# A two-layer windowed-attention feed-forward stage, written as one program for all engines

## The edit

The four functions are replaced by classes whose methods give each engine's instructions for one part; `ffn` puts them into a single block in which each engine runs both layers from end to end. Tiles and banks are allotted once and shared by parts, and semaphores stand for what the barriers held apart. The loads of a part are issued while an earlier part runs. Scaling of the rotation tables and the casts of the mask go to GpSimd. The layer norm of the gated unit is computed in two halves of 8 tiles: counts and moments of the first half stand among the last window tiles, and the second half after the first gate. The order of the last window tiles on TensorE is interleaved with the first transposes and products of the gated unit. The last layer adds straight into the residual. The core of the diff:

```diff
...
+class FfnStart:
...
+    def gpsimd_late(self, pool, ident):
+        t, filled = self.t, self.filled
+        pool.memset(t.kT[:, :, 0:FF_WIN], 0.0).then_inc(filled, 1)
+        pool.memset(t.v_own[:, :, :, FF_HD:FF_HD + 1], 1.0).then_inc(filled, 1)
+        pool.wait_ge(filled, 2)
+        pool.memset(t.v_prev[0:FF_WIN, 0], 0.0).then_inc(filled, 1)
+        pool.wait_ge(filled, 3)
+        pool.wait_ge(self.mask_loaded, 16)
+        pool.tensor_copy(t.maskb[:], t.mask.rearrange("p k (o n) -> p k o n", o=1).to_broadcast(
+            [P, 2, FF_HEADS // 2, P])).then_inc(self.cast, 1)
+        pool.tensor_copy(t.identb[:], ident[:]).then_inc(self.cast, 1)
...
+class FfnQkv:
...
+    def scale_rot(self, pool):
+        rot, srow, half = self.t.rot, self.t.srow, self.HALF
+        pool.wait_ge(self.start.scales_loaded, 64)
+        pool.wait_ge(self.rot_loaded, 16)
+        for i in range(2):
+            row = srow[:, self.layer, i, :].rearrange("p (o e) -> p o e", o=1)
+            pool.tensor_tensor(rot[:, i, 0], rot[:, i, 0], row.to_broadcast([P, QT, FF_HD]), ALU.mult).then_inc(self.table_ready, 1)
+            for a, b in ((0, half), (half, 0)):
+                sinrow = row[:, :, b:b + half].to_broadcast([P, QT, half])
+                pool.tensor_tensor(rot[:, i, 1, :, a:a + half], rot[:, i, 1, :, a:a + half], sinrow,
+                                   ALU.mult).then_inc(self.table_ready, 1)
...
+    def tensor(self, pe):
+        w = self.t.w
+        self.turn_h(pe, 0)
+        pe.wait_ge(self.w_loaded, 16)
+        pe.wait_ge(self.h_zero, 1)
+        if self.prev is not None:
+            pe.wait_ge(self.prev.added, NCH)
+        for t in range(NT):
+            own = self.hT[:, t * P:(t + 1) * P]
+            if t % 4 == 0:
+                pe.wait_ge(self.h_kept, 2 * (t // 4) + 2)
+            since(pe, self.products, 3 * (t - 1))
+            since(pe, self.squared, t - 1)
+            for i in range(2):
+                mm = pe.matmul(self.slots[:, t % 2, i, :], own, w[:, i * FF_INNER:(i + 1) * FF_INNER], start=True, stop=True)
+            mm.then_inc(self.qk_done, 1)
+            since(pe, self.v_kept, t)
+            pe.matmul(self.vp, own, w[:, 2 * FF_INNER:], start=True, stop=True).then_inc(self.v_done, 1)
+            if t % 4 == 1 and t // 4 + 1 < NCH:
+                self.turn_h(pe, t // 4 + 1)
+            if t >= 3:
+                self.turn(pe, t - 3)
...
+class FfnWindows:
...
+    def store_h(self, sp, c):
+        u, h = self.t.u, self.t.h
+        if c == 0:
+            sp.wait_ge(self.h_clear, 1)
+        sp.wait_ge(self.added, 4 * c + 4)
+        lo, end = 4 * c, 4 * c + 4
+        sp.dma_start(h[1:P, lo:end, 64:D], u[0:P - 1, lo:end, 64:D]).then_inc(self.h_stored, 16)
+        last = end if end % QT else end - 1
+        sp.dma_start(h[0:1, lo + 1:last + 1, 64:D], u[P - 1:P, lo:last, 64:D]).then_inc(self.h_stored, 16)
...
+    def tensor(self, pe):
+        qkv = self.qkv
+        self.score(pe, 0)
+        for t in range(NT - 3, NT):
+            qkv.turn(pe, t)
+        for t in range(1, NT):
+            self.score(pe, t)
+            if t >= 2:
+                self.times_v(pe, t - 2)
+            self.turn(pe, t - 1)
+            if t >= 3:
+                self.turn_o(pe, t - 3)
+            if t >= 4:
+                self.project(pe, t - 4)
...
+    def scalar(self, act, glu):
+        qkv = self.qkv
+        qkv.keep(act, NT - 2)
+        self.exp(act, 0)
+        qkv.keep(act, NT - 1)
+        for t in range(1, NT):
+            if t == NT - 1:
+                glu.root(act, 0)
+            self.exp(act, t)
+            self.keep(act, t - 1)
+            if t >= 3:
+                self.keep_o(act, t - 3)
...
+    def vector(self, dve, glu):
+        for t in range(NT):
+            self.largest(dve, t)
+            if t == NT - 1:
+                glu.invert(dve, 0)
+            self.lessen(dve, t)
+            if t == NT - 1:
+                glu.apply(dve, 0)
+            if t >= 2:
+                self.normalise(dve, t - 2)
+            if t >= 4:
+                self.add(dve, t - 4)
+            if t in (10, 14):
+                glu.count(dve, (t - 10) // 4)
+            if t == NT - 2:
+                glu.moments_of(dve, 0)
...
+N_ON_GP = (5, 6, 7)
+class FfnGlu:
...
+    def bias(self, pool, c):
+        u, x = self.t.u[:, 4 * c:4 * c + 4, :], self.x[:, 4 * c:4 * c + 4, :]
+        pool.wait_ge(self.win.h_stored, 32 * NCH if c == NCH - 1 else 32 * (c + 1))
+        pool.wait_ge(self.win.h_copied, 4 * (c + 1))
+        if c == 0:
+            pool.wait_ge(self.loaded, 16 * 11)
+        b2v = self.t.b2[:].rearrange("p (o n) -> p o n", o=1).to_broadcast([P, 4, D])
+        pool.tensor_tensor(u, u, b2v, ALU.add).then_inc(self.biased, 1)
+        if self.last:
+            pool.wait_ge(self.biased, c + 1)
+            pool.tensor_tensor(x, x, u, ALU.add).then_inc(self.joined, 1)
...
+    def gpsimd(self, pool, half):
+        pool.wait_ge(self.rstd_ready, half + 1)
+        for t in N_ON_GP:
+            self.normalise(pool, 8 * half + t, self.normed_p)
...
+    def count(self, dve, c):
+        dve.wait_ge(self.win.h_stored, 32 * (c + 1))
+        dve.wait_ge(self.win.h_copied, 4 * (c + 1))
+        for t in range(4 * c, 4 * c + 4):
+            dve.bn_stats(self.stats[:, t, :], self.t.h[:, t, :]).then_inc(self.counted, 1)
...
+    def root(self, act, half):
+        act.wait_ge(self.moments, 7 * half + 7)
+        ssq = self.ssq[:, 8 * half:8 * half + 8]
+        act.activation(ssq, ssq, ACT.Sqrt).then_inc(self.std_ready, 1)
...
+    def turn(self, pe, c):
+        half, second = c // 2, c % 2
+        on_gp = 8 - len(N_ON_GP)
+        pe.wait_ge(self.normed_v, on_gp * half + (on_gp if second else 4))
+        if second:
+            pe.wait_ge(self.normed_p, len(N_ON_GP) * (half + 1))
+        if c == 0:
+            pe.wait_ge(self.win.lessened, 2 * NT)
+        if c >= 2:
+            pe.wait_ge(self.n_kept, c)
+            pe.wait_ge(self.win.added, NT)
+        for j in range(4):
+            mm = pe.transpose(self.n_bank[c][:, j * P:(j + 1) * P], self.t.h[:, 4 * c + j, :], self.ident[:])
+        mm.then_inc(self.n_turned, 1)
...
+    def tensor(self, pe):
+        win = self.win
+        win.times_v(pe, NT - 2)
+        win.turn(pe, NT - 1)
+        win.turn_o(pe, NT - 3)
+        win.project(pe, NT - 4)
+        self.turn(pe, 0)
+        win.times_v(pe, NT - 1)
+        win.turn_o(pe, NT - 2)
+        win.project(pe, NT - 3)
+        self.turn(pe, 1)
+        self.up(pe, 0, 0)
+        win.turn_o(pe, NT - 1)
+        win.project(pe, NT - 2)
+        self.up(pe, 0, 1)
+        win.project(pe, NT - 1)
+        self.up(pe, 0, 2)
+        for c in range(1, NCH):
+            for j in range(3):
+                self.up(pe, c, j)
+            if c + 1 < NCH:
+                self.turn(pe, c + 1)
+            self.down(pe, c - 1)
+        self.down(pe, NCH - 1)
...
+    def scalar(self, act):
+        win = self.win
+        win.keep(act, NT - 1)
+        win.keep_o(act, NT - 3)
+        self.keep(act, 0)
+        win.keep_o(act, NT - 2)
+        self.keep(act, 1)
+        win.keep_o(act, NT - 1)
+        for c in range(NCH):
+            for j in range(3):
+                self.gelu(act, c, j)
+            if c == 0:
+                self.root(act, 1)
+            elif c + 1 < NCH:
+                self.keep(act, c + 1)
...
+    def vector(self, dve):
+        win = self.win
+        win.normalise(dve, NT - 2)
+        win.add(dve, NT - 4)
+        win.normalise(dve, NT - 1)
+        win.add(dve, NT - 3)
+        self.count(dve, 2)
+        win.add(dve, NT - 2)
+        win.add(dve, NT - 1)
+        self.gate(dve, 0, 0)
+        self.count(dve, 3)
+        self.moments_of(dve, 1)
+        self.gate(dve, 0, 1)
+        self.gate(dve, 0, 2)
+        self.invert(dve, 1)
+        self.apply(dve, 1)
+        for c in range(1, NCH):
+            for j in range(3):
+                self.gate(dve, c, j)
+            self.add(dve, c - 1)
+        self.add(dve, NCH - 1)
+    ident = cst["ident"]
+        tiles = FfnTiles(st)
+        start = FfnStart(st, x, tiles, d)
+        stats = (start.ln.stats, start.ln.mean, start.ln.diff, start.ln.ssq, start.ln.rstd)
+        qkvs, wins, glus = [], [], []
+        for layer in range(FF_DEPTH):
+            qkvs.append(FfnQkv(st, tiles, d, layer, ident, start))
+            wins.append(FfnWindows(st, tiles, layer, ident, start, qkvs[-1]))
+            glus.append(FfnGlu(st, tiles, d, layer, ident, wins[-1], stats, x))
+            qkvs[-1].link(glus[-2] if layer else None)
+        layers = tuple(zip(qkvs, wins, glus))
+            @block.sync
+            def _(sp):
+                qkvs[0].load_w(sp)
+                qkvs[0].load_rot(sp)
+                start.sync(sp)
+                start.sync_late(sp)
+                for layer, (qkv, win, glu) in enumerate(layers):
+                    if layer >= 1:
```

(174 more changed lines are left out.)

741 lines of the change are left out of this document (430 added, 311 removed).

## The program it belongs to

```python
def _layer(x, wqkv, qs, ksc, wo, lg, lb, w1, b1, w2, b2):
    h = shift_token(x)                  # second half of the features one token later
    q, k, v = jnp.split(h @ wqkv, 3, axis=-1)       # 8 heads of 64
    q, k = l2norm(q) * qs, l2norm(k) * ksc
    q, k = rotary_xpos(q, k)
    o = local_attention(q, k, v)        # windows of 64, own and previous window
    x = x + o @ wo
    h = shift_token(x)
    h = (h - h.mean(-1)) / jnp.sqrt(h.var(-1) + 1e-05) * lg + lb
    a, g = jnp.split(h @ w1 + b1, 2, axis=-1)       # 341 each
    return x + (a * jax.nn.gelu(g, approximate=False)) @ w2 + b2

# the feed-forward block: x = x + (two layers of _layer)(layernorm(x))
```

## Where the time went without the edit

| what | us |
| --- | --- |
| median of 3 runs (lowest to highest) | 3176.82 (3174.72 to 3178.22) |
| the profiled execution | 3160.18 |
| its span | 3158.5 |

### Its profile

How to read it: one execution, slowest core, us unless ns; L and a number is a source line. 1 busy time by engine, 2 the same in 40 slices (tenths; PEclk the granted TensorE clock), 3 DMA queues, 4 the chain that set the end, 5 groups by cost and what they waited for, 6 DMA issues and landing times. The chain is left out here.

```text
span 3158.5 us, 60245 instructions
## 1 busy us (share of the span) xinstructions
PE 2455.4 (78%) x20734; PEld 1552.3 (49%) x20734; DVE 2087.4 (66%) x3493; ACT 1548.1 (49%) x2590; POOL 890.9 (28%) x1311
## 2 busy tenths in 40 slices
PE   3699999999767777758679678647888888866667
PEld 1466676666535545537547437422332333334454
DVE  4688888888786576568696396456566556644554
ACT  1466666666444344338554254223444444443443
POOL 1443434343262153100070170112222222221220
PEclk7799999999888898879899898876777777878889
DMA  8566666666220011000120120041111111100000
GB/s 201 133 145 143 147 144 144 149 143 148 55 70 15 14 45 25 14 4 1 32 53 6 26 53 5 14 176 37 41 40 40 40 34 37 40 15 5 12 8 21
DMA packets 248665, 195.74 MB, mean 62 GB/s; under 512 B 60884, under 2 KB 213993, under 8 KB 246473
## 3 DMA queue, kind: packets, MB, share of 16 engines
q1 hardware_dynamic: 247976, 192.70, 24.5%
q10 hardware_dynamic: 544, 1.08, 0.3%
HBM read 112.69 MB, written 62.01 MB: 55 GB/s over the span
## 5 line engine op out<-in xcount | busy, mean ns | idle before, releaser
L2338 ACT ACTIVATE dh_probT<-dh_tt 128x1024 f32<-128x1024 f32 x288 | 291.5, 1028 | 369.2 <-PE dh_tt L2110 369.2
L772 DVE TENSOR_REDUCE ah_negmax<-ah_scores 128x1 f32<-128x1024 f32 x256 | 313.5, 1225 | 8.8
L2271 DVE TENSOR_REDUCE dh_tile_max<-dh_sa 128x8 f32<-128x1024 f32 x192 | 234.7, 1222 | 110.9 <-PE dh_sa L2075 110.5
L817 ACT ACTIVATE ah_prob<-ah_scores,ah_negmax 128x1024 f32<-128x1024 f32 x256 | 284.6, 1112 | 18.5 <-DVE ah_negmax L772 13.8
L669 PE MATMUL ah_turned<-ident_s,ah_prob 128*128 128x128 f32 x2048 | 273.9, 277 | 8.1 <-DVE ah_probT L757 7.6
L801 ACT ACTIVATE ah_probT<-ah_turned 128x512 f32<-128x512 f32 x256 | 153.7, 600 | 220.9 <-PE ah_turned L669 220.9
L847 POOL TENSOR_TENSOR ah_far<-ah_masks,ah_raw 128x512 f32<-128x512 f32 x128 | 134.3, 1049 | 404.4 <-ACT ah_raw L807 399.5
L669 PEld LDWEIGHTS ah_turned<-ident_s,ah_prob 128*128 128x128 f32 x2048 | 232.4, 146 | 23.0 <-issue 16.4
L2139 PE MATMUL dh_outp<-dh_probT,dh_v 128*32 128x512 f32 (+3 forms) x1536 | 236.8, 661 | 3.3 <-ACT dh_outT L2343 2.5
L757 DVE COPY ah_probT<-ah_turned 128x512 f32<-128x512 f32 x256 | 175.4, 685 | 30.1 <-PE ah_turned L669 30.0
L2271 DVE TENSOR_REDUCE dh_tile_max<-dh_sb 128x4 f32<-128x512 f32 x192 | 132.0, 688 | 91.9 <-PE dh_sb L2075 91.9
(11 more groups left out here) (500 smaller groups left out, 6022.1 us busy)
## 6 DMA issues: line engine op xcount, KB each, us to landing
aa_win<-ah_band SPq DMA_DIRECT2D x128, 256.0 KB, 4.2
ah_pwin<-aa_win SPq DMA_DIRECT2D x128, 192.0 KB, 3.3
ah_cwin<-aa_win SPq DMA_DIRECT2D x128, 192.0 KB, 3.6
ffn0a_v_prev<-ffn0a_v_own SPq DMA_DIRECT2D x14, 520.0 KB, 4.6
ffn1a_v_prev<-ffn1a_v_own SPq DMA_DIRECT2D x14, 520.0 KB, 4.4
dh_q_s<-df_qh SPq DMA_DIRECT2D x64, 96.0 KB
dh_k_s<-df_kh SPq DMA_DIRECT2D x64, 96.0 KB
dh_q_t<-df_qh SPq DMA_DIRECT2D x64, 96.0 KB, 2.4
```

The source lines that it names most:

```text
L772: dve.tensor_reduce(negmax[:, s % 2:s % 2 + 1], row, AX.X, ALU.max, negate=True).then_inc(max_ready, 1)
L817: act.activation(prob[:, s % 2, :], scores[:, s % 2, :, :].rearrange("p b c -> p (b c)"), ACT.Exp, bias=negmax[:, s % 2:s % 2 + 1], accum_ ...
L2271: dve.tensor_reduce(dst, src, AX.X, ALU.max).then_inc(s_max, 1)
L2338: act.activation(probT[:, j], tt[:, (TS * par + j) % 2], ACT.Exp).then_inc(exp_done, 1)
```

## Timing with the edit

New time over old: 0.9638, so faster.

| | kernel before | changed kernel |
| --- | --- | --- |
| median, us (4 runs each) | 3175.86 (3174.72 to 3178.22) | 3059.47 (3057.83 to 3064.45) |
| ratio, 95% interval | | 0.9638 (0.9625 to 0.9651) |
| profiled execution: time, span, us | 3160.18, 3158.5 | 3064.45, 3062.7 |
| first feed-forward block, us | 491.4 | 434.1 |
| second feed-forward block, us | 491.2 | 436.1 |

The medians differ by 116.4 us. The two blocks, from the first statistics of their norm to those of the next stage, lost 57.3 and 55.1 us, 112.4 together. The two spans differ by 95.8 us only: in the profiled execution of the changed kernel the first attention, which the change doesn't touch, ended 16 us later (first block at 888.96 us, before at 872.93). The profiled execution of the kernel before lies 15.7 us under the median of its own runs, so it is the odd one of the two.

What follows compares the result with a forecast made beforehand. VectorE bounds the projection, TensorE the windows and gates; the change acts on gaps between them. Per block 18 + 30 + 15 = 63 us, less 5, is 58; twice, 3176.8 - 116 = 3061 us, between 3030 and 3095.

Steps and rivals of the forecast that it cites:

- start of the block: At the block's first start: gains less than other borders, since tables, weights and scales arrive together; 3 us.
- projection to windows, 2 layers: Of 12 us between VectorE's last product and first score reduction, 9 us go, as scores need only first turned tiles; twice.
- windows to gated unit, 2 layers: Of 24.7 us from last window addition to first gate, 15 us go, as half the norm moves beside the windows; twice.
- first layer to second: Of 14.3 us from last addition to next layer's first product, 9 us go with the barrier and scales' load; once.
- end of the block: The final addition to the residual and its barrier give 3 us.
- taken off for table changes and statistics among the windows: 5 us per block subtracted for ScalarE's table changes and statistics among the window tiles, leaving 58 per block.
- The way to a slower end: VectorE and GpSimd waits on shifted stores stretch 64 window tiles by 2 us each: 128 us back, 3189 us.

## Review

### Why the prediction was right in its time, with two terms that missed

The prediction was 3061 us, and 3059.47 were measured. It said that the stages keep their pace and that the gaps between them shrink, by 58 us in each of the two feed-forward blocks; the blocks shrank by 57.3 and 55.1 us in the traces. Term by term, as means per block:

| step of the prediction | foreseen, us | measured, us |
| --- | --- | --- |
| start of the block | 3 | 7.2, and 1.1 in the projection behind it |
| projection to windows, 2 layers | 18 | 17.3 at the second tile |
| windows to gated unit, 2 layers | 30 | 27.2 |
| first layer to second | 9 | 9.9 |
| end of the block | 3 | 2.5 |
| taken off for table changes and statistics among the windows | -5 | -8.2 in the tail, -0.8 in the other stretches |
| sum | 58 | 56.2 |

**Main cause of the measured gain.** Each engine now starts a part's work while the part ahead is still running: of the 112.4 us that the two feed-forward blocks lost (from 982.6 to 870.2 us; the medians differ by 116.4), 73.8 returned when the old order at the borders and barriers at all ten of them were put back. Taken back alone, the first scores behind the projection's last transposes cost 23.2 us, and the gated unit's norm in one piece behind the windows 19.8. If these two add, the ten barriers held the other 30.8 us, some 3 us each. Read border by border in the traces, against a kernel with the same order and no barrier, it was 2.7 us from projection to windows, 4.0 from windows to gated unit and 2.7 between the layers, so the size doesn't hang on the sum. How much of it is the barrier itself and how much is lost overlap isn't shown.

The kernel with barriers was still 38.6 us faster in the blocks than the kernel before: 14.7 us at the starts of the two blocks, 14.5 between the layers, 5.0 at the ends, 2.3 in the projections of the first layers, 3.2 at the windows' starts, and 1.0 lost behind the windows. Loads ahead, table scaling on GpSimd and the direct addition to the residual were not tried one by one, so these 38.6 us are placed, not divided by cause.

**Where the mechanism was right.** The gap from projection to windows didn't close fully because the last transposes still stand ahead of the second tile: the first maximum followed VectorE's last product by 1.3 us and the second came 9.1 us later, so that 8.7 us of that gap were gained where 9 were foreseen. The second half of the norm did wait for the last shifted store behind the first gate, 8.69 us of idle VectorE in its timeline. VectorE can't pass that wait: with six ready gates put ahead of it, the wait fell to 2.03 us and the blocks took 8.3 us less. The Trainium skill, PSUM — Partial Sum Buffer, section Engine vs sequencer instructions, says that the queues of ScalarE, VectorE and GpSimdE are strictly first in, first out; the trace agrees, as the gates ran ahead of the wait only where the program has them ahead of it.

**The start was mis-sized.** The prediction took 3 us, since tables, weights and scales arrive together. VectorE still waited 6.17 us for the table that GpSimd scales; but before, it waited 5.0 us for the scales, scaled the table itself, and waited 5.4 us more for the first projection, all one after another. From the block's first statistics to the first product it took 21.3 us before and 14.3 after, 7.2 us less on average over the two blocks.

**What was taken off was too small.** The prediction took off 5 us per block for table changes and for statistics among the window tiles, and it did not think of the new order on TensorE. From the last maximum to the last window addition 18.0 us passed on average instead of 13.9. Three things stand in that stretch: two table loads of 1.28 us ahead of the last exponential, the norm's first half on VectorE, and the gated unit's first products ahead of the last projection. With the window tiles finished before any of those products, and the third chunk counted behind the last additions, the stretch took 15.1 us; with the norm's first half taken out as well, 13.9. So of the 4.1 us per layer 2.9 are the early transposes and products with the third count, and 1.2 the root and the first half of the norm.

The first of these two runs made the blocks 18.3 us shorter than the change did and the kernel, by the two ratios, 0.65% faster than it. So the early work stood in the way of the store that the second half of the norm waits for: 11.7 of the 18.3 us are the tail. Another 6.3 us lie behind the wait for that store. In the changed kernel TensorE stood idle there for 7.9 us and ran its next products at a granted clock of 0.53, 2.08 us for two of them (first layer); with the early products moved into the wait it stood idle for 2.8 us, and the same two took 1.13 us at 1.00.

**Luck in the total.** The two misses nearly cancelled: per block 5.3 us too little were foreseen for the start and the projection behind it, and 4.0 too little were taken off. The borders from windows to gated unit gave 2.8 us less than foreseen. The blocks gained 112.4 us instead of 116, and 4.0 us that the traces place nowhere, and no term covers, brought the median within 2 us of the forecast. That the time was met so closely is luck; that the gaps pay and by about how much is not.

**The way to a slower end** did not come: window tiles kept their pace, with 68.0 us from the second maximum to the last against 67.6 before, as means of four layers.

### What to carry to other kernels

Joining stages pays for what stands at the border: count, for each border, the drain and fill that overlap, what a barrier adds (some 3 us here) and the loads that move ahead; here all three were of like size. When the next stage's first work is put among the last tiles of a stage, ask first whether those tiles feed a store or a transfer that something later waits for; if so, they go first, and the new work fills the wait, which here also went with a higher clock of TensorE behind it (1.00 instead of 0.53 in the first layer). A gap ends when its second tile starts, not its first.

### What the runs showed of the hardware

TensorE's clock falls at the border even without a barrier. In the changed kernel eight transposes took 1.06 us, and 1.94 us after 3.65 us of idle TensorE; the stretch from 972.7 to 983.1 us shows a granted clock of 0.52, near the 1.2 GHz level, between stretches at 1.00. In TensorE's timeline (start, us, operation, idle before):

```profile
970.44 1.06 PE L1136 MATMUL ffn_banks<-ident_s,ffn_work 128*128 128x128 f32 x8 [1.76 <-issue]
975.15 1.94 PE L1136 MATMUL ffn_banks<-ident_s,ffn_work 128*128 128x128 f32 x8 [3.65 <-POOL ffn_work L1253]
```

The shifted copy is stored in two parts, and the record that is long is not the part that takes the time. In the queue's own timeline the part on 127 partitions has a record of 0.70 us and the part on a single partition one of 6.53 us. But the first part is 508 runs of 256 bytes and the second three, and the packets of 256 bytes leave one close behind another, some 15 ns apart on average, from 1070.65 to 1078.14 us; the count that waits for both starts at 1078.63 us. The last row is the DMA view of 1070.6 to 1077.2 us, with 443 of these 511 packets at 17 GB/s. Why the second record is long isn't shown.

```profile
1069.31 0.70 SPq L1280 DMA_DIRECT2D ffn_h<-ffn_u  x1
1070.05 6.53 SPq L1282 DMA_DIRECT2D ffn_h<-ffn_u  x1
DMA packets 443, 0.11 MB, mean 17 GB/s; under 512 B 443, under 2 KB 443, under 8 KB 443
```

A table load of ScalarE took 1.28 us, and the square root started 1.30 us after the load's start. The Trainium skill, ScalarE: Activation LUTs, section What ACT_TABLE_LOAD costs, gives about 1283 ns for the load and adds a drain of about 1380 ns; the first figure agrees, and no drain of that size stands in this trace, where the activation ahead of the load ended at 1050.57 us and the load started at 1050.58.
